# Cross attention with its norm in the same block, the next layer's first keys projected a layer early, and key and value projections spread over all steps

**Trace summary.** One profiled execution on the slowest core, in us unless ns is written; L12 is line 12 of the kernel. 1 busy time (PEld: TensorE's weight loads), 2 busy tenths in 40 slices (PEclk: granted clock), 3 DMA queues, 4 the chain that ended last, 5 costly groups with the idle time before them and its releaser, 6 DMA issues. The chain is left out here.

```text
span 3119.9 us, 59442 instructions
## 1 busy us (share of the span) xinstructions
PE 2668.3 (86%) x22338; PEld 1472.7 (47%) x22338; DVE 2259.2 (72%) x3266; ACT 1989.3 (64%) x4003; POOL 650.2 (21%) x591
## 2 busy tenths in 40 slices
PE   1899999995479999999768996567699999999398
PEld 1344444442234444444346774444344444444276
DVE  2788878885678887888456666457588888784687
ACT  1587877876448777787534554335388778786355
POOL 2222222210322222221032111133322212120231
PEclk9799999997579999998679998769699999897599
DMA  5322222210132222220010000000322222220100
GB/s 140 125 86 80 80 76 78 85 42 8 30 136 86 86 80 70 86 85 34 11 62 11 1 1 7 12 22 1 109 89 84 80 83 86 86 75 1 43 1 14
DMA packets 42478, 184.74 MB, mean 59 GB/s; under 512 B 6940, under 2 KB 13596, under 8 KB 42196
## 3 DMA queue, kind: packets, MB, share of 16 engines
q1 hardware_dynamic: 41684, 179.93, 17.4%
q0 software_dynamic: 512, 1.05, 0.1%
HBM read 114.34 MB, written 66.63 MB: 58 GB/s over the span
## 5 line engine op out<-in xcount | busy, mean ns | idle before, releaser
L762 DVE TENSOR_REDUCE L_partmax<-L_guard 128x2 f32<-128x804 f32 x1536 | 1480.0, 994 | 317.2 <-PE L_guard L575 287.5
L716 ACT ACTIVATE L_probs<-L_score 128x512 f32<-128x512 f32 (+1 forms) x2688 | 1364.2, 565 | 394.2 <-PE L_score L590 385.5
L608 PE MATMUL L_o_ps<-L_probs,L_vx 128*32 128x256 f32 (+1 forms) x9984 | 856.7, 418 | 16.3 <-issue 16.3
L590 PE MATMUL L_score<-L_qs,L_kst 32*128 32x256 f32 (+1 forms) x4992 | 777.6, 348 | 15.3 <-ACT L_probs L716 15.3
L575 PE MATMUL L_guard<-L_kst,L_qg 32*128 32x402 f32 x3072 | 693.5, 470 | 56.2 <-DMA L_kst<-key_stacks 41.9
L590 PEld LDWEIGHTS L_score<-L_qs,L_kst 32*128 32x128 f32 (+1 forms) x4992 | 491.2, 191 | 472.8 <-ACT L_probs L716 205.2
L575 PEld LDWEIGHTS L_guard<-L_kst,L_qg 32*128 32x128 f32 x3072 | 294.1, 195 | 194.9 <-DVE L_partmax L762 82.6
L608 PEld LDWEIGHTS L_o_ps<-L_probs,L_vx 128*32 128x32 f32 (+1 forms) x9984 | 205.1, 111 | 236.3 <-issue 137.2
L1460 ACT ACTIVATE e_gated<-e_g_ps 128x512 f32<-128x512 f32 x224 | 133.9, 598 | 266.6 <-PE e_g_ps L1372 266.2
L861 POOL CAST L_tqh<-L_tq 128x256 fp32r<-128x256 f32 x96 | 38.8, 405 | 1179.7 <-ACT L_tq L694 1179.3
L1527 DVE TENSOR_TENSOR e_hid<-e_gated,e_l_ps 128x512 f32<-128x512 f32 x224 | 154.0, 688 | 155.5 <-PE e_l_ps L1372 148.4
(11 more groups left out here) (345 smaller groups left out, 2900.4 us busy)
## 6 DMA issues: line engine op xcount, KB each, us to landing
L_kst<-key_stacks SPq DMA_DIRECT2D x96, 800.5 KB, 4.4
key_stacks<-L_khigh SPq DMA_DIRECT2D x48, 800.5 KB, 6.7
L_ctxT<-in_ctxT SPq DMA_DIRECT2D x24, 800.5 KB, 4.7
key_stacks<-L_klow SPq DMA_DIRECT2D x24, 800.5 KB, 7.5
e_w_stage<-in_L_experts SPq DMA_DIRECT2D x8, 768.0 KB, 4.3
key_stacks<-ones_line SPq DMA_DIRECT2D x6, 800.5 KB
e_w_stage<-in_L_experts SPq DMA_DIRECT2D x8, 384.0 KB, 5.1
e_w_stage<-in_L_experts SPq DMA_DIRECT2D x8, 192.0 KB, 3.8
```

Source lines behind the costliest of these rows:

```text
L590: done = nc.tensor.matmul(ps[0:chunk_rows(c), (c - 2 * i) * S:(c - 2 * i + 1) * S], kst[s % G][rows, keys(c)], qs[s % 2][rows, :], start=T ...
L608: last = nc.tensor.matmul(o_ps[32 * j:32 * j + 32, 0:S], vx[0:rows, g * J + j, c, :], probs[place][0:rows, c % 2, :], start=c == 0, stop=c ...
L716: nc.scalar.activation(probs[unit % PROBS][0:rows, :, :].rearrange("p c q -> p (c q)")[:, 0:wide], score_ps[n % SBANKS][0:rows, 0:wide], A ...
L762: nc.vector.tensor_reduce(partmax[:, q, 2 * half:2 * half + 2, run], bank(n)[:, :].rearrange("p (a w) -> p a w", a=2)[:, :, 0:RUN], axis=A ...
```

**Starting point.**

- median of 3 runs: 3121.2 us (3115.38 to 3134.22)
- profiled execution: 3121.73 us, span of its records 3119.9 us, mean granted TensorE clock 0.876
- whole span, busy: PE 86%, DVE 72%, ACT 64%, POOL 21%
- layer 0's attention, 140 to 680 us: PE 530.63 of 540 us, DVE 447.26, ACT 429.85, POOL 116.14, granted clock 0.95
- layer 1's attention, 940 to 1420 us: PE 472.31 of 480 us, DVE 396.66, ACT 382.49, POOL 104.95, granted clock 0.95
- layer 3's attention, 2260 to 2800 us: PE 530.65 of 540 us, DVE 447.52, ACT 430.95, POOL 115.37, granted clock 0.95

**Task.**

```python
def _L3_xcond_ref(query, key, value, tau, delta, Wq, bq, Wk, bk, Wv, bv, Wo, bo):
    q = _split_heads(query @ Wq.T + bq)
    k = _split_heads(key @ Wk.T + bk)
    v = _split_heads(value @ Wv.T + bv)
    scores = jnp.einsum('bhqd,bhkd->bhqk', q, k)
    scores = scores * tau[:, :, None, None] + delta[:, None, None, :]
    scores = scores / jnp.sqrt(jnp.asarray(DK, scores.dtype))
    p_attn = jax.nn.softmax(scores, axis=-1)
    x = jnp.einsum('bhqk,bhkd->bhqd', p_attn, v)
    x = x.transpose(0, 2, 1, 3).reshape(query.shape[0], -1, H * DK)
    return x @ Wo.T + bo
...
x = x + _L0_xcond_ref(_layernorm(x, axis=-1), ctx_1024, ctx_1024, condB_tau[:, None], fside_BxS2_0, ...)
x = x + _L0_ffn_ref(_layernorm(x, axis=-1), ...)
x = x + _L1_xcond_ref(_layernorm(x, axis=-1), ctx_1024, ctx_1024, ...)
x = x + _L1_ffn_ref(...)
x = x + _L2_xcond_ref(...)
x = x + _L2_ffn_ref(...)
x = x + _L3_xcond_ref(_layernorm(x, axis=-1), ctx_1024, ctx_1024, ...)
x = x + _L3_ffn_ref(...)
```

**Patch.**

- The three norms in front of the cross attentions become part of the attention's block: the code of `norm` moves into a class whose parts each engine runs at the head of the same block, with the banks of the guards as the transposes' PSUM. The attention's loads are issued while the norm runs.
- Layers 1 and 3 no longer project their first batch's keys. The attention in front (layer 0 for 1, layer 1 for 3) does it as a ninth batch in its last five steps, with the next layer's `wk` and `bk`, and writes it to the stack; layers 1 and 3 start with reading `kst`.
- A batch's pieces are spread over four steps, two in each (`K0 K1` in the last step of the batch two before, `K2 K3`, `V0 V1`, `V2 V3` in the first three steps of the batch before). Batch 1 has all its `K` pieces in step 0.
- The first batch's `V` pieces come after the guards 3, 6, 9 and 12 of step 0 and no longer ahead of them; `scores(0, 0, 0)` comes after one guard of step 1 and no longer after four.
- Building `wq` and `taubq`, and splitting layer 0's first keys, goes from VectorE to GpSimd; the fill of `vx` comes behind the first queries.

```diff
-PIECES = [0, 1, 3, 4]
+PIECES = [0, 4]
+FIRST_PIECES = [0, 1, 3, 4]
...
+def piece_batch(s):
+    b, g = divmod(s, G)
+    return b + 2 if g == G - 1 else b + 1
...
-def side_items(s, i):
+def side_items(s, i, batches):
     b, g = divmod(s, G)
     items = []
-    if g < 2 and i in PIECES and b + 1 < B:
-        items.append(f"{'KV'[g]}{PIECES.index(i)}")
+    if s == 0:
+        items += [f"K{FIRST_PIECES.index(i)}"] if i in FIRST_PIECES else []
+    elif i in PIECES and piece_batch(s) < batches:
+        name, half = [("K", 2), ("V", 0), ("V", 2), ("K", 0)][g]
+        if name == "K" or piece_batch(s) < B:
+            items.append(f"{name}{half + PIECES.index(i)}")
...
-FIRST_SIDE = ["K0", "K1", "K2", "K3", "Q0", "Q1", "V0", "V1", "V2", "V3"]
+FIRST_KEYS, FIRST_QUERIES = ["K0", "K1", "K2", "K3"], ["Q0", "Q1"]
+FIRST_VALUES = {3: "V0", 6: "V1", 9: "V2", 12: "V3"}
...
         for layer in (0, 1):
-            norm(nc, t, m, f"L{layer}a", False)
-            attention(nc, t, m, stack, layer)
+            attention(nc, t, m, stack, layer, {0: 1, 1: 3}[layer])
...
-        norm(nc, t, m, "L3a", False)
-        attention(nc, t, m, stack, 3)
+        attention(nc, t, m, stack, 3, None)
...
+class Norm:
...
+def attention(nc, t, m, stack, layer, following):
+    tag = f"L{layer}"
+    own_keys = layer == 0
+    first_keys = FIRST_KEYS if own_keys else []
+    batches = B if following is None else B + 1
+    SCORE_RING, GUARD_RING = rings(first_keys, batches)
...
+        parts = Norm(nc, t, m, f"{tag}a", False, None, lambda n, *shape: sb(f"norm_{n}", *shape), lambda n: sem(f"norm_{n}"),
+                     [guard_ps[i // 2][:, i % 2 * 512:i % 2 * 512 + 512] for i in range(4)])
...
         @block.sync
...
-            write_stacks(0)
-            for g in range(G):
+            if own_keys:
+                write_stacks(0)
+            fill_stack(0, 0)
+            if not own_keys:
+                load_context(0)
+            for g in range(1, G):
                 fill_stack(0, g)
+            if following is not None:
+                sp.dma_start(wk[1][:, :], t[f"L{following}_WkT"]).then_inc(next_in, 16)
+                sp.dma_start(bk[1][:, :], t[f"L{following}_xcond_bk"][:, None]).then_inc(next_in, 16)
             sp.wait_ge(score_filled, SCORE_RING[-1, "V3"] + 1)
             load_context(1)
             for b in range(B - 1):
                 write_stacks(b + 1)
                 fill_stack(b + 1, 0)
-                if b + 2 < B:
-                    sp.wait_ge(score_filled, SCORE_RING[b * G + 1, "V3"] + 1)
+                fill_stack(b + 1, 1)
+                if b + 2 < batches:
+                    sp.wait_ge(score_filled, SCORE_RING[b * G + 2, "V3"] + 1)
                     load_context(b + 2)
-                for g in range(1, G):
-                    fill_stack(b + 1, g)
+                fill_stack(b + 1, 2)
+                fill_stack(b + 1, 3)
+            if following is not None:
+                write_stacks(B)
+                sp.wait_ge(stack_out, 48 * split(B))
+                sp.wait_ge(next_in, 32)
...
         @block.tensor
...
+            for name in first_keys:
+                keys_or_values(name, 0, SCORE_RING[-1, name])
+            parts.tensor(pe)
+            pe.wait_ge(w_in, LOADS * 16)
+            pe.wait_ge(parts.by_scalar, 1)
+            pe.wait_ge(wq_ready, 4)
+            for name in FIRST_QUERIES:
+                queries(int(name[1]), SCORE_RING[-1, name])
+            pe.wait_ge(parts.by_scalar, 2)
+            pe.wait_ge(parts.by_vector, 2)
+            for k in range(GUARDS):
+                guard(0, k)
+                if k in FIRST_VALUES:
+                    keys_or_values(FIRST_VALUES[k], 0, SCORE_RING[-1, FIRST_VALUES[k]])
+            turn_max(0, GUARD_RING[0, "R"])
+            guard(1, 0)
+            scores(0, 0, 0)
+            for k in range(1, AHEAD):
+                guard(1, k)
...
         @block.gpsimd
...
-            nc.gpsimd.memset(vx[:, :, :, :], 1.0).then_inc(vx_cleared, 1)
-            pool.wait_ge(vx_cleared, 1)
             nc.gpsimd.memset(vc[:, :, :], 0.0).then_inc(vx_cleared, 1)
-            pool.wait_ge(vx_cleared, 2)
+            nc.gpsimd.memset(wq[:, :, :], 0.0).then_inc(wq_ready, 1)
             pool.wait_ge(w_in, LOADS * 16)
+            pool.wait_ge(wq_ready, 1)
+            for part in range(3):
+                nc.gpsimd.tensor_copy(wq[:, :, :].rearrange("p g (j r) -> p g j r", j=J)[:, :, :, part * DK:(part + 1) * DK],
+                                      wq_in[:, :, part, :].rearrange("p g (j e) -> p g j e", j=J)).then_inc(wq_ready, 1)
+            for g in range(G):
+                last = nc.gpsimd.tensor_scalar(taubq[:, g, :], m["tau"][:, :], bq[:, g:g + 1], m["one_rows"][:, 0:1], ALU.mult, ALU.add)
+            last.then_inc(taubq_ready, 1)
+            if own_keys:
+                split_keys(0)
             split_queries(0)
             split_queries(1)
+            nc.gpsimd.memset(vx[:, :, :, :], 1.0).then_inc(vx_cleared, 1)
+            pool.wait_ge(vx_cleared, 2)
             for g in range(G - 1):
                 spread(0, g)
+            pool.wait_ge(parts.stepped, parts.steps["normalised"])
...
             for b in range(B):
                 spread(b, G - 1)
                 split_queries(b * G + 2)
-                if b + 1 < B:
+                if b + 1 < batches:
                     split_keys(b + 1)
                 split_queries(b * G + 3)
                 if b + 1 < B:
+                    split_queries(b * G + 4)
                     spread(b + 1, 0)
-                    split_queries(b * G + 4)
                     spread(b + 1, 1)
                     split_queries(b * G + 5)
                     spread(b + 1, 2)
```

More of the change, by code:

```diff
@@ L100, in late_items, with rings @@
     return []
-FIRST_SIDE = ["K0", "K1", "K2", "K3", "Q0", "Q1", "V0", "V1", "V2", "V3"]
+FIRST_KEYS, FIRST_QUERIES = ["K0", "K1", "K2", "K3"], ["Q0", "Q1"]
+FIRST_VALUES = {3: "V0", 6: "V1", 9: "V2", 12: "V3"}
 def next_scores(s, i):
     return (s, i + 1) if i < PERIODS - 1 else (s + 1, 0)
-def rings():
+def rings(first_keys, batches):
     score, guard = {}, {}
-    for name in FIRST_SIDE:
+    for name in (*first_keys, *FIRST_QUERIES, *FIRST_VALUES.values()):
         score[-1, name] = len(score)
@@ L136, in rings @@
                 score[s2, J * i2 + h] = len(score)
-            for name in side_items(s, i):
+            for name in side_items(s, i, batches):
                 score[s, name] = len(score)
@@ L268, in _, with __init__, sync, vector @@
             sp.wait_ge(stored, 16)
+class Norm:
+    def __init__(self, nc, t, m, tag, rms, xn, sb, sem, banks):
+        self.nc, self.t, self.m, self.rms, self.banks = nc, t, m, rms, banks
+        self.turn = xn is None
+        self.xn = sb("xn", [P, TOK]) if self.turn else xn
+        self.square = sb("square", [P, TOK])
+        stat = sb("stat", [P, 8, TILES])
+        self.total, self.minus_mean, self.squares, self.power, self.spread, self.rstd = (stat[:, i, :] for i in range(6))
+        self.gain = sb("gain", [P, D])
+        self.stepped, self.squared, self.rooted, self.turned, self.taken, self.gain_in, self.first_normalised = (
+            sem(n) for n in ("stepped", "squared", "rooted", "turned", "taken", "gain_in", "first_normalised"))
+        self.by_scalar, self.by_vector = sem("by_scalar"), sem("by_vector")
+        self.x3 = m["x"][:, :].rearrange("p (n d) -> p n d", d=D)
+        self.xn3 = self.xn[:, :].rearrange("p (n d) -> p n d", d=D)
+        self.square3 = self.square[:, :].rearrange("p (n d) -> p n d", d=D)
+        self.steps = {}
+    def sync(self, sp):
+        if self.rms:
+            sp.dma_start(self.gain[:, :], self.t["L3_ffn_norm_scale"][None, :].to_broadcast([P, D])).then_inc(self.gain_in, 16)
+            sp.wait_ge(self.gain_in, 16)
+    def vector(self, dve):
+        nc, x3, xn3, square3, steps = self.nc, self.x3, self.xn3, self.square3, self.steps
+        total, minus_mean, squares, power, spread, rstd = self.total, self.minus_mean, self.squares, self.power, self.spread, self.rstd
+        first, rest = slice(0, BY_SCALAR), slice(BY_SCALAR, TILES)
+        n = 0
+        def per_token(a, tiles):
+            return a[:, tiles, None].to_broadcast([P, tiles.stop - tiles.start, D])
+        def done(instruction):
+            nonlocal n
+            n += 1
+            instruction.then_inc(self.stepped, 1)
+            dve.wait_ge(self.stepped, n)
+        for part in (first, rest):
+            done(nc.vector.tensor_reduce(total[:, part], x3[:, part, :], axis=AX.X, op=ALU.add))
+            done(nc.vector.tensor_scalar(minus_mean[:, part], total[:, part], -1.0 / D, None, ALU.mult))
+            steps.setdefault("mean", n)
+        done(nc.vector.tensor_tensor(xn3[:, rest, :], x3[:, rest, :], per_token(minus_mean, rest), ALU.add))
+        done(nc.vector.tensor_tensor(square3[:, rest, :], xn3[:, rest, :], xn3[:, rest, :], ALU.mult))
```

(167 more changed lines are left out.)

156 lines of the change are left out of this document (32 added, 124 removed).

**Estimate beforehand.** The prediction took TensorE to bound the attention inside the steps and a serial chain to bound its start. Its terms were 3121 - 52 + 8 - 8, about 3068 us, 8 in 10 between 3036 and 3094.

**After the run.** Run time went down by 3.8%.

| | before | after |
|---|---|---|
| median | 3127.71 us (4 runs, 3115.38 to 3151.81) | 3010.22 us (4 runs, 3006.63 to 3017.75) |
| ratio, 95% interval | | 0.9618 (0.9555 to 0.9682) |
| profiled execution, span | 3119.9 us | 3008.6 us |
| mean granted TensorE clock | 0.876 | 0.900 |

The kernel is 3.8% faster, about twice the forecast gain. The 111.3 us between the two spans lie here. Times are read from the exponentials of ScalarE, 28 in a step; a batch runs from its first exponential to that of the next (the last one to the last exponential of the attention).

A forecast was written before the change was run, and what follows sets the result against it.

The forecast's parts named there:

- The starts of layers 1 and 3: First guard of layers 1 and 3 some 26 us sooner each, only the query path left behind the norm; together -52 us.
- the value pieces among the guards: First batch's value pieces placed among the first guards: claimed to cost 2 to 3 us a layer.
- the earlier first scores: First scores issued sooner at an attention's start: claimed to give back about the 2 to 3 us a layer.
- Layer 0's start: Layer 0 still makes its own keys, its last weight load held by a full queue; counted as 0.
- The ninth batch: Next layer's first keys projected in layers 0 and 1: claimed to cost TensorE 3.8 us each, +8 us in all.
- Spreading the pieces: Pieces spread over a batch's steps: claimed to even out steps that TensorE already fills, -8 us.
- The way to a slower kernel: Context load 6 us late for the first key piece in about 21 batches: 126 us back, time near 3194 us.

**Why the prediction was wrong.**

The main cause of the measured gain: in the third and fourth step of every batch (an attention runs 32 steps, four to a batch) TensorE waited 0.55 us at one place, about 3 us into the step: 0.24 us for a PSUM bank of the scores and 0.31 us for the copy of the last step's output out of its single PSUM bank. Behind these waits its clock fell from 2.4 to 1.2 GHz for some microseconds, a dip, in 28 of the 42 such steps between the third and the 28th of an attention. The change puts a piece of a key or value projection at that place in nearly every step. In the 18 middle batches of the three attentions the dips cost 55.8 us before and 1.4 us after, and a batch at full clock takes 76.4 us instead of 77.4, another 18 us, most of it the idle time itself. Three runs show the place as the cause. With only the query product moved there, in the kernel before, the dips went and it took 3075.69 us (0.9823 of before). With the pieces spread as evenly but later in the step, the changed kernel took 3147.0 us (1.004 of before), and all of the gain was lost. With useless products added to those steps at another place, the kernel before kept its dips and took 3205.98 us (1.0223 of before).

Point by point:

- *The starts of layers 1 and 3, -26 us each, because only the query path would be left behind the norm:* right. They came 23.1 and 24.7 us sooner (the prediction's own rows, 30.8 less 5.5, give 25.3 and not 26). The first guard product came 3.2 us behind the norm's last copy instead of 30.8, released by the split queries and no longer by the read of the key stack; the value pieces among the guards took 2.9 us back in layer 3 (23.2 us from first guard to first exponential, for 20.3), and the earlier first scores gave none of it back, though the prediction had counted that as even. With each layer making its own keys beside the norm, the two starts were only 7.6 and 10.0 us shorter than before; the early keys bring the rest.
- *Layer 0's start, 0:* about right, +3.4 us. The setup's stack rows still fill the queue (of their 1024 packets of 6404 bytes at least 88 had not started at 46 us before, and at least 24 after): the key products began at 60.20 us for 61.60, and what comes behind them took more than that back.
- *The ninth batch, +8 us for projecting the next layer's first keys in layers 0 and 1:* not seen. Layers 0 and 1, from first to last exponential, took 618.3 and 614.8 us with it and, in the kernel before with the pieces spread and nothing else, so without it, 618.1 and 620.2. The next layer's key pieces fill the same place in two more steps: the 28th step takes 19.25 us with them, and without them 17.82 us at full clock but 20.30 us with a dip.
- *Spreading the pieces, -8 us, as evening out steps that TensorE already fills:* this is the step that failed. It measured -72 us in the middle batches, and the spreading alone took the kernel before from 3135.59 to 3059.52 us. The prediction had the numbers in view, 1.6% idle and a clock of 0.95, but took them as a small remainder spread over steps that "TensorE already fills". Both sat in half of the steps: a third step was 17.82 us with the clock at 1.00 and 20.36 us with the same 198 matmuls and a dip. The falls of the clock alone cost 55.8 us in the middle batches; the prediction didn't ask what came just ahead of them. So this term was too small by a factor of nine, and its reason (even filling) was wrong as well: even filling at another place loses everything.
- *The way to a slower kernel, a context load that comes late for the first key piece of each batch:* it didn't come. TensorE's idle time ahead of the key products in the whole kernel after is 60.2 us, the one wait at layer 0's start:

```profile
L666 PE MATMUL L_score<-L_ctxT,L_wk 128*128 128x512 f32 x192 | 98.2, 598 | 60.2 <-DMA L_ctxT<-in_ctxT 60.2
```

Sum as measured in the profiled executions: 3.4 - 23.1 - 24.7 at the starts, -72.2 in the middle batches, +3.5 and +0.3 in the first and last ones, +1.5 behind the attentions, -111.3 us in all. The forecast's terms were -52, +8 and -8 (they add up to 3069 us, for the 3068 stated).

What stays open is why the same two waits brought the clock down in 28 of 42 third and fourth steps and not in the other 14, and which of the two counts; no run here changed that alone. It is open too whether any work would do at that place: what filled it was each time a projection over the full 128x128 array (keys, values or queries), and no run put another kind of product there.

**What to carry to other kernels.**

Where TensorE is nearly always busy, as here in 98% of the time, and its granted clock is below 1.00, look at what stands just ahead of each fall: here the idle time was 0.55 us, and the half clock behind it cost 1 to 5 us. Fill a known wait of TensorE, such as that for the copy out of a single PSUM bank, with work that is ready (a projection for later), in every round of the loop and in the queue ahead of the waiting matmuls; moving one product there took the kernel before from 3134.03 to 3075.69 us with no work added. A share of busy time averaged over unlike steps hides this: cut the trace by step first.

**What the runs showed of the hardware.**

Behind two waits of 0.24 and 0.31 us, ahead of the matmuls at 1010.92 and 1011.73 of the kernel before, in a step that is otherwise full, the granted clock fell to 1.2 GHz: in the 6.90 us behind them it was 0.56 on the mean and 54 matmul records ran, in the 10.04 us after that 0.96 and 112. The same waits were followed by such a fall in 28 of 42 steps. The low clock can outlast its step: with the pieces put back in the changed kernel, three of the 24 falls lasted 34.1 us. With the query product moved, and 0.16 us of idle time in a step instead (17.66 busy of 17.82), no fall came in 41 of the 42 third and fourth steps between the third and the 28th of an attention.

The Trainium skill, "TensorE: Matmul & The Clock Gate", section "A second HAM failure mode: psum-queue depth-cycling", tells of a kernel whose TensorE idles for short times between groups of matmuls as it cycles through PSUM banks, so that its clock goes up and down. This case's trace agrees: both waits, 0.24 and 0.31 us, are for a PSUM bank, and of 25 dips in the middle batches one is left when they are filled. Here, though, the idle time came once in a step of 17.8 us and not between all groups of matmuls.
